# Gathering embeddings in 10 instructions of 128 rows in place of 11 of 117, in a recommendation tower

## The chip, the cores and the metric

The kernel runs on one core of one Trainium2 chip. The metric is device time in microseconds (us); lower is better. Of the kernel before there are three runs; their median is used.

## The reference, cut to what matters

512 samples each have 39 categorical fields. Field f of a sample picks one row of 16 floats from table f. These embeddings go through three cross layers and a small perceptron:

```python
e  = stack([tbl_f[ids[:, f]] for f in range(39)], axis=1)        # (512, 39, 16)
xk = e
for W in (f0, f1, f2):                                            # 39*39x128, 128*39x128, 128*39x128
    z   = einsum('bfd,bgd->bfgd', e, xk).reshape(b, f*g, d)
    cur = einsum('bpd,pm->bmd', z, W)
    outs.append(cur); xk = cur
z = sum(concatenate(outs, axis=1), axis=-1)                       # (512, 384)
h = relu(concatenate([z, dense_ctx], 1) @ W_top1 + b_top1)        # 400 -> 512
h = relu(h @ W_top2 + b_top2)                                     # 512 -> 256
y = h @ W_top3                                                    # (512, 1)
```

## The kernel before

A *chunk* is 32 samples: 32 x 16 = 512 columns (sample, dimension). There are 16 chunks, and each is 4 *tiles* (k = 0 to 3) of 128 columns, 64 tiles in all. Every engine has its own written-out program: body 0, a loop over the middle chunks, and the last chunks. Semaphores tie them together.

**The gather (GpSimd, POOL).** All 39 tables lie behind one another in HBM, and `base` holds the first row of each. One indirect DMA fetches one table row per partition. In `emb` partition s*39 + f is field f of sample group s (3 groups of 11, 11 and 10 samples), and the free index i is the sample in the group: so a chunk takes 11 gathers (`gather`, L366) of 117 rows, the last of 78 because the third group has one sample less. The ids of all chunks are added to `base` once at the start (L419) into `rows_all`; `set_rows` (L358) copies one chunk's 11 columns to `rows_now` or `rows_b`. Chunk 0 is gathered in another order: its first 3 gathers (`HEAD`) hold the 8 samples of tile 0, which is worked on ahead of the rest (`collect_head` on TensorE). Then come the gathers of chunk 1 into `emb_b`, and then body 0.

In body c, POOL gathers chunk c+3 (body 0: chunk 2, and from k = 2 on chunk 3) between its additions. `GATHERS_AT` sets which: gathers 0 and 1 in tile k = 2 (after its last addition), 2 to 4 in k = 3, 5 to 7 in k = 0 of the next body, and 8 to 10 in its k = 1. Body 0 has 7 in k = 0 and 4 in k = 1 for chunk 2. The last chunk's gathers end in body 13; bodies 14 and 15 have none.

**The additions (POOL).** For each tile POOL adds the second layer's parts: `sum4` in L383, L390 (waits for ScalarE's `prod`) and L394 (waits for VectorE's `accd`), then `sum2` in L399 and `x2` in L412. TensorE takes `x2` of tile t in `g_part` (L763), which stands after the last group of tile t+1 in TensorE's order. If `x2` is late, TensorE waits there with everything behind it.

**Through HBM (SyncE, SP).** `store_x0` and `store_rest` write a chunk's embeddings, field by field, twice one below the other, into a DRAM scratch of 2 x 39 rows of 512 floats. `load_x0` reads them back as `spread` (every field three times) and as seven pieces `rot`, each rotated by three fields more (the second copy makes the rotation wrap), and as `x0c` (39 x 512), which TensorE transposes (L752). VectorE multiplies `rot` by `spread` (`form_pairs`, L611): 20 rotations cover all pairs of fields, three per piece, 7 pieces. TensorE weighs each with `w0` (`weigh_pairs`, L742). The result X1 is the first layer.

**The second layer (TensorE).** For each tile 10 groups of three matmuls (L796, L797, L798) multiply X1's tile by `f1`. VectorE (L651) and ScalarE (L513) scale each result by x0 and add. This is most of the time. The third layer and the perceptron follow after the last chunk.

At the start SP loads ids, base, constants and weights, and waits for the 3 head gathers before the second piece of `f1`; then it waits for the other 8 gathers of chunk 0, stores and loads them.

Of the kernel before, what the change touches and what calls it, by code (L numbers as in the profile page):

```python
# [18 lines left out]


# [5 lines left out]
B, F, D, M = 512, 39, 16, 128  # L26
FP = F + 1
TILE = 128
# [10 lines left out]
FULL = CB - (GS - 1) * GPC  # L39
NCH = B // CB  # L40
NT = NCH * TPC
SHIFTS = F // 2 + 1
SPT = 3
# [3 lines left out]
ZMAX = max(ZROWS)  # L47
# [48 lines left out]
def tower_kernel(nc, args, out):  # L96
# [3 lines left out]
    with ctx:  # L100
        def sb(name, shape, dt=fp32):
            return ctx.enter_context(nc.sbuf_tensor(name, shape, dt))
# [9 lines left out]
        mask = sb("mask", [128, TB])  # L112
        base = sb("base", [GROWS, 1], i32)
        w0 = sb("w0", [ZMAX, ZT, M])
# [6 lines left out]

        ids_all = sb("ids_all", [GROWS, NCH, GPC], i32)
        rows_all = sb("rows_all", [GROWS, NCH, GPC], i32)
        rows_now = sb("rows_now", [GROWS, GPC], i32)
        rows_b = sb("rows_b", [GROWS, GPC], i32)
        emb = sb("emb", [GROWS, GPC, D])
        emb_b = sb("emb_b", [GROWS, GPC, D])
        x0t = sb("x0t", [128, TPC, F])
# [51 lines left out]

        scratch_t = nc.dram_tensor("x0_scratch", (2 * F, CHUNK), fp32)
        scratch = scratch_t.ap()
# [68 lines left out]
        POOL_STEPS = AG  # L251
        CONST_DMAS, MLP_DMAS = 2, 7

        def chunks(eng, body):
# [19 lines left out]
        def _(sp):  # L274
            def store_x0(where, before=None):

                if before is not None:
                    sp.wait_ge(x0c_in, before * 16 + 16)
                    sp.wait_ge(spread_in, before * 16 + 16)
                    sp.wait_ge(first_in, before * (16 * FIRST_LOADS) + 16 * FIRST_LOADS)  # L280
                    sp.wait_ge(mid_in, before * (16 * MID_LOADS) + 16 * MID_LOADS)
                    sp.wait_ge(rest_in, before * (16 * REST_LOADS) + 16 * REST_LOADS)
                for s in range(GS):
                    n = GPC if s < GS - 1 else FULL
                    src = where[s * F:(s + 1) * F, 0:n, :].rearrange("f (o i) d -> f o (i d)", o=1)
                    sp.dma_start(bass.AP(tensor=scratch_t, offset=s * GPC * D,
                                         ap=[[CHUNK, F], [F * CHUNK, 2], [1, n * D]]),
                                 src.to_broadcast([F, 2, n * D])).then_inc(scratch_in, 16)

            def store_rest():  # L290

                for s in range(GS):
                    src = emb[s * F:(s + 1) * F, HEAD:GPC, :].rearrange("f (o i) d -> f o (i d)", o=1)
                    sp.dma_start(bass.AP(tensor=scratch_t, offset=(s + 1) * TILE,
                                         ap=[[CHUNK, F], [F * CHUNK, 2], [1, TILE]]),
                                 src.to_broadcast([F, 2, TILE])).then_inc(scratch_in, 16)

            def load_x0(c, before=None):
                sp.wait_ge(scratch_in, c * (16 * GS) + 16 * GS)
# [17 lines left out]
            sp.dma_start(ids_all[:, :, :].rearrange("p c i -> p (c i)"), args["ids"]).then_inc(ids_in, 16)  # L317
            sp.dma_start(base[:, :], args["base"]).then_inc(ids_in, 16)
# [5 lines left out]
            for i, groups in enumerate(W1_PIECES):  # L324
# [4 lines left out]
                sp.dma_start(w1raw[:, cols], args["w1"][:, cols]).then_inc(w1_in[i], 16)  # L329
            sp.wait_ge(emb_in, 16 * (GPC - HEAD))  # L330
            store_rest()
# [25 lines left out]
        def _(pool):  # L357
            def set_rows(c, where, first=False):  # L358

                if not first:  # L360
                    pool.wait_ge(emb_in, c * (16 * GPC) - 16 * (GPC + HEAD))
                    pool.wait_ge(scratch_in, c * (16 * GS))
                nc.gpsimd.tensor_copy(where[:, :], rows_all[:, bass.ds(c, 1), :].rearrange("p o i -> p (o i)")
                                      ).then_inc(rows_set, 1)

            def gather(i, rows, to, landed, short=FULL):  # L366
                n = GROWS if i != short else GROWS - F
                nc.gpsimd.indirect_dma_start(  # L368
                    out=to[0:n, i, :], out_offset=None, in_=args["tables"],
                    in_offset=bass.IndirectOffsetOnAxis(ap=rows[0:n, i:i + 1], axis=0)).then_inc(landed, 16)  # L370

            def body(c, first=False, gathers=(True, True)):

                gathers_at = GATHERS_FIRST if first else GATHERS_AT
                for k in range(TPC):
# [25 lines left out]
                    if first and k == 0:  # L401
                        pool.wait_ge(scratch_in, 16 * GS)
                        pool.wait_ge(head_done, 1)
                        set_rows(2, rows_now, first=True)
                        pool.wait_ge(rows_set, 3)
                    elif k == BEGIN_AT and gathering:
                        set_rows(c + 3, rows_now)
                        pool.wait_ge(rows_set, c + 4)
                    pool.wait_ge(pool_step, t * POOL_STEPS + 4)
# [15 lines left out]
            pool.wait_ge(rows_set, 2)  # L425
            for i in range(GPC):
                gather(i, rows_now, emb, head_in if i < HEAD else emb_in, short=HEAD - 1)
            for i in range(GPC):
# [306 lines left out]
        def _(pe):  # L735
# [81 lines left out]
            def collect_head():  # L817

                for s in range(GS):
                    rows, n = (F * (GS - 1), HEAD) if s < GS - 1 else (GROWS, HEAD - 1)  # L820
                    to = TILE + s * HEAD * D
                    done = nc.tensor.matmul(MISC[0:F, to:to + n * D], ident[0:rows, s * F:(s + 1) * F],
                                            emb[0:rows, 0:n, :].rearrange("p i d -> p (i d)"), start=True, stop=True)
                done.then_inc(head_done, 1)
# [97 lines left out]
def constants(np, sizes):  # L922

    mask = np.zeros((128, TB), np.float32)
    mask[np.arange(128), np.arange(128) // D] = 1.0
    first = np.cumsum([0] + sizes[:-1]).astype(np.int32)

    c_turn = np.zeros((F, TURNS + ZMAX), np.float32)
    at = np.arange(TURNS)
    c_turn[(at // SPT + at % SPT) % F, at] = 1.0  # L930
    c_turn[np.arange(ZMAX) // SPT % F, TURNS + np.arange(ZMAX)] = 1.0
    return {"c_turn": c_turn, "c_mask": mask, "c_ident": np.eye(128, dtype=np.float32), "base": np.tile(first, GS).reshape(GROWS, 1)}

# [52 lines left out]
```

## Time and profile before

| | |
|---|---|
| runs | 669.23, 668.1, 669.87 us; median 669.23 |
| profiled execution | 668.1 us, of it span 666.1 us |
| granted TensorE clock | 0.985 |
| DMA traffic | 45.36 MB, mean 68 GB/s |
| software DMA queue (the gathers) | 5632 packets, 1.31 MB |

The span runs from the first to the last instruction of the profiled execution; 2.0 us lie around it. PE is TensorE's matmuls, PEld its weight loads, DVE VectorE, ACT ScalarE, POOL GpSimd, SPq the queue of SyncE. A busy share is an average over the whole span and says nothing on which engine is late at a given place.

### The profile page before, as it was taken

To read this page: it belongs to the slowest core of one execution; us is meant where nothing else is said; L and a number is where in the kernel's file an instruction comes from. 1 tells how busy PE (TensorE), PEld (TensorE's weight loads), DVE (VectorE), ACT (ScalarE), POOL (GpSimd) and SP (SyncE) were. 2 spreads that over 40 slices of the span, in tenths; PEclk is the share of its full clock that TensorE was granted. 3 is DMA by queue.
4 is the path that set the end of the run, shared out by engine and by line. 5 is a ranking of instruction groups with operands and counts; after the bars stand their busy time and mean duration, and the time that the engine had idled before them with its cause. 6 is when DMAs were issued, how large, how long until landed. Compare 5 with 4: busy or idle time off the path is not lost.

```text
span 666.1 us, 13157 instructions
## 1 busy us (share of the span) xinstructions
PE 641.0 (96%) x2571; PEld 471.4 (71%) x2571; DVE 531.3 (80%) x1691; ACT 430.1 (65%) x1375; POOL 518.0 (78%) x527
## 2 busy tenths in 40 slices
PE   6599999999999999999999899999999999999888
PEld 5466777777777777777777677777777777874663
DVE  2657978888887889798979788788979897975892
ACT  2454677676666767666677666676766667785661
POOL 6768888888888888888888798888888965666330
PEclk8889999999999999999999999999999999998999
DMA  6445404040403122130304040403112030200000
GB/s 196 137 122 189 130 6 139 3 140 2 140 3 120 24 86 57 48 94 21 122 12 131 2 141 2 128 16 88 55 58 85 25 116 6 77 1 0 1 0 0
DMA packets 31648, 45.36 MB, mean 68 GB/s; under 512 B 7081, under 2 KB 14748, under 8 KB 31378
## 3 DMA queue, kind: packets, MB, share of 16 engines
q1 hardware_dynamic: 26002, 43.90, 21.0%
q0 software_dynamic: 5632, 1.31, 2.0%
q8 instruction: 5, 0.08, 0.0%
q14 instruction: 9, 0.07, 0.0%
HBM read 42.65 MB, written 2.52 MB: 68 GB/s over the span
## 4 chain that ended last, share of the span: by engine, by line
PE 81%; POOL 8%; issue 3%; DVE 2%; ACT 2%; DMA 1%; SPq 1%; ACTq 0%; DVEq 0%; POOLq 0%
PE Y L796 20%; PE Y L797 19%; PE Y L798 19%; PE X L742 12%; PE MISC L763 5%; POOL emb L368 5%; DVE w1l L718 2%; PE Y L866 1%; POOL sum L394 1%; PE Y L913 1%; ACT w1h L578 1%; POOL sum L390 1%; PE MISC L752 1%; SPq L308 1%; POOL sum L399 1%
## 5 line engine op out<-in xcount | busy, mean ns | idle before, releaser
L651 DVE SCALAR_TENSOR_TENSOR accd<-Y,x0t,accd 128x128 f32<-128x128 f32 x1216 | 334.9, 342 | 52.7 <-PE Y L798 52.3
L513 ACT ACTIVATE prod<-Y,x0t 128x128 f32<-128x128 f32 x1024 | 290.9, 377 | 60.4 <-PE Y L798 57.6
L796 PE MATMUL Y<-w1h,x1h 128*128 128x512 f32 (+1 forms) x640 | 295.5, 462 | 2.5 <-DVE x1l L687 1.3
L797 PE MATMUL Y<-w1l,x1h 128*128 128x512 f32 (+1 forms) x640 | 247.5, 387 | 0.0
L798 PE MATMUL Y<-w1h,x1l 128*128 128x512 f32 (+1 forms) x640 | 246.8, 386 | 0.0
L368 POOL DMA_INDIRECT emb<-in_tables,rows_now x165 | 165.7, 1004 | 46.5 <-issue 35.4
L796 PEld LDWEIGHTS Y<-w1h,x1h 128*128 128x128 f32 x640 | 120.5, 188 | 48.8 <-DVE accd L651 10.6
L797 PEld LDWEIGHTS Y<-w1l,x1h 128*128 128x128 f32 x640 | 120.8, 189 | 42.7 <-issue 18.3
L798 PEld LDWEIGHTS Y<-w1h,x1l 128*128 128x128 f32 x640 | 120.5, 188 | 24.2
L742 PE MATMUL X<-pairs,w 126*128 126x512 f32 (+1 forms) x224 | 114.0, 594 | 0.4 <-DVE pairs L611 0.4
L483 ACT COPY G<-MISC 128x320 f32 (+1 forms) x64 | 47.5, 742 | 87.1 <-PE MISC L763 86.1
L394 POOL TENSOR_TENSOR sum<-sum,accd 128x512 f32<-128x512 f32 x64 | 82.2, 1284 | 25.8 <-DVE accd L651 21.7
L651 DVE SCALAR_TENSOR_TENSOR accd<-Y,x0t,prod 128x128 f32<-128x128 f32 x256 | 72.1, 344 | 36.8 <-ACT prod L513 27.0
L383 POOL TENSOR_TENSOR sum<-prod 128x512 f32<-128x512 f32 x64 | 82.1, 1283 | 12.1 <-ACT prod L513 11.6
L390 POOL TENSOR_TENSOR sum<-sum,prod 128x512 f32<-128x512 f32 x64 | 83.2, 1300 | 4.3 <-ACT prod L513 1.2
L611 DVE TENSOR_TENSOR pairs<-rot,SPREAD 126x512 f32<-126x512 f32 x105 | 70.9, 676 | 0.0
L399 POOL TENSOR_TENSOR sum<-sum 128x256 f32<-128x256 f32 x64 | 47.1, 735 | 5.0
L742 PEld LDWEIGHTS X<-pairs,w 126*128 126x128 f32 x224 | 42.5, 193 | 9.3 <-DVE pairs L611 1.4
L763 PE MATMUL MISC<-diag,x 128*128 128x320 f32 x128 | 46.3, 443 | 2.5 <-POOL x L412 2.4
L463 ACT ACTIVATE diag<-x0t,mask 32x156 f32<-32x156 f32 x128 | 46.9, 412 | 0.9
L718 DVE TENSOR_TENSOR w1l<-G,w1h 128x512 fp32r<-128x512 f32 x39 | 33.2, 921 | 8.8 <-ACT w1h L578 8.7
L763 PEld LDWEIGHTS MISC<-diag,x 128*128 128x128 f32 x128 | 22.6, 191 | 20.2 <-POOL x L412 12.9
(103 smaller groups left out, 316.4 us busy)
## 6 DMA issues: line engine op xcount, KB each, us to landing
rot<-x_scratch SPq DMA_DIRECT2D x105, 252.0 KB
spread<-x_scratch SPq DMA_DIRECT2D x15, 252.0 KB
emb<-in_tables,rows_now POOLq DMA_INDIRECT x165, 4.7
w<-in_w SPq DMA_DIRECT2D x1, 2496.0 KB, 12.0
x_scratch<-emb SPq DMA_DIRECT2D x28, 53.6 KB
rot<-x_scratch SPq DMA_DIRECT2D x7, 189.0 KB
x0c<-x_scratch SPq DMA_DIRECT2D x15, 78.0 KB
G<-in_w SPq DMA_DIRECT2D x1, 1024.0 KB, 5.0
```

The source lines that it names most:

```text
L368: nc.gpsimd.indirect_dma_start(out=to[0:n, i, :], out_offset=None, in_=args["tables"], in_offset=bass.IndirectOffsetOnAxis(ap=rows[0:n, i: ...
L383: nc.gpsimd.tensor_tensor(sum4[:, :], prod[:, par, 1, :], prod[:, par, 2, :], ALU.add).then_inc(pool_step, 1)
L390: nc.gpsimd.tensor_tensor(sum4[:, :], sum4[:, :], prod[:, par, 3, :], ALU.add).then_inc(pool_step, 1)
L394: nc.gpsimd.tensor_tensor(sum4[:, :], sum4[:, :], accd[:, par, :, :].rearrange("p a m -> p (a m)"), ALU.add).then_inc(pool_step, 1)
L513: done = nc.scalar.activation(prod[:, par, a, i * M:(i + 1) * M], Y[(k * NG + g) % NY][:, i * M:(i + 1) * M], ACT.Copy, scale=x0t[:, k, f: ...
L611: nc.vector.tensor_tensor(pairs[0:rows, z % NZ, cols], rot[0:rows, z, cols], other[0:rows, cols], ALU.mult).then_inc(pairs_ready, 1)
L651: nc.vector.scalar_tensor_tensor(out=acc, in0=src, scalar=x0t[:, k, f:f + 1], in1=other, op0=ALU.mult, op1=ALU.add).then_inc(acc_step, 1)
L742: nc.tensor.matmul(X1[:, cols], w0[0:rows, z, :], pairs[0:rows, z % NZ, cols], start=(z == 0), stop=(z == ZT - 1)).then_inc(pairs_used, 1)
L763: nc.tensor.matmul(MISC[:, 0:FP * TB], x2[:, k % 2, :], diag[:, k, :, :].rearrange("p b f -> p (b f)"), start=True, stop=True).then_inc(g_ ...
L796: nc.tensor.matmul(out_y, x1h[:, here], w1h[:, cols], start=True, stop=False)
L797: nc.tensor.matmul(out_y, x1h[:, here], w1l[:, cols], start=False, stop=False)
L798: nc.tensor.matmul(out_y, x1l[:, here], w1h[:, cols], start=False, stop=True).then_inc(y_done, 1)
```

## The change

The embeddings get a dummy 40th field (its ids are 0 and its base is 0; it gets no weight). The 32 samples of a chunk are now 3 groups of 10 and 2 spare samples. 3 x 40 = 120 partitions hold the groups. The 8 partitions left hold the spare ones: partition 120 + j has fields 5j to 5j + 4, two samples each, along the free index. So a chunk is 10 gathers of 128 rows. Chunk 0 keeps 11 gathers (8 samples in 3, the other 24 in 8), of 120 rows, the third of 80.

- `base` is 128 x 10 in place of 117 x 1, since the spare partitions need another base in each column.
- Chunk 0's row numbers are added first (128 x 11) and gathered directly from `rows_all` (`gather_first`, no copy). The rest (128 x 150) is added between the third and the fourth gather, then `set_rows` for chunk 1.
- `GATHERS_AT`'s last range in k = 1 is now 8 to 9, for each chunk. In body 0 it is 6 in k = 0 and 4 in k = 1.
- The stores are three of 40 rows x 2 x 160 floats, and two more (one for each copy) of 8 x 5 x 32 floats; `load_x0` of chunks 1 to 15 and `set_rows` wait for all five. Chunk 0's stores stay three (40 rows in place of 39).
- The scratch has 2 x 40 rows. The rotation runs over 40 fields: 21 rotations, still 7 pieces, and the weights and `c_turn` are laid out for it.

```diff
-GPC = -(-CB // GS)
+GPC = CB // GS
+SPARE = CB - GS * GPC
+GPC0 = -(-CB // GS)
-GATHERS_FIRST = [range(0, 7), range(7, GPC), range(0, 2), range(2, 5)]
+GATHERS_FIRST = [range(0, 6), range(6, GPC), range(0, 2), range(2, 5)]
-GROWS = GS * F
+GROWS = GS * FC
+FPS = GPC // SPARE
+SROWS = FC // FPS
-SHIFTS = F // 2 + 1
+SHIFTS = FC // 2 + 1
...
                 for s in range(GS):
-                    n = GPC if s < GS - 1 else FULL
-                    src = where[s * F:(s + 1) * F, 0:n, :].rearrange("f (o i) d -> f o (i d)", o=1)
+                    src = where[s * FC:(s + 1) * FC, 0:GPC, :].rearrange("f (o i) d -> f o (i d)", o=1)
...
+                for copy in range(2):
+                    sp.dma_start(bass.AP(tensor=scratch_t, offset=copy * FC * CHUNK + GS * GPC * D,
+                                         ap=[[FPS * CHUNK, SROWS], [CHUNK, FPS], [1, SPARE * D]]),
+                                 where[GROWS:128, 0:GPC, :].rearrange("j (f i) d -> j f (i d)", f=FPS)
+                                 ).then_inc(scratch_in, 16)
...
-            def gather(i, rows, to, landed, short=FULL):
-                n = GROWS if i != short else GROWS - F
+            def gather(i, rows, to, landed):
                 nc.gpsimd.indirect_dma_start(
-                    out=to[0:n, i, :], out_offset=None, in_=args["tables"],
-                    in_offset=bass.IndirectOffsetOnAxis(ap=rows[0:n, i:i + 1], axis=0)).then_inc(landed, 16)
+                    out=to[:, i, :], out_offset=None, in_=args["tables"],
+                    in_offset=bass.IndirectOffsetOnAxis(ap=rows[:, i:i + 1], axis=0)).then_inc(landed, 16)
+
+            def gather_first(i):
+                n = GROWS if i != HEAD - 1 else GROWS - FC
+                nc.gpsimd.indirect_dma_start(
+                    out=emb[0:n, i, :], out_offset=None, in_=args["tables"],
+                    in_offset=bass.IndirectOffsetOnAxis(ap=rows_all[0:n, i:i + 1], axis=0)
+                ).then_inc(head_in if i < HEAD else emb_in, 16)
...
             pool.wait_ge(ids_in, 32)
-            nc.gpsimd.tensor_tensor(rows_all[:, :, :].rearrange("p c i -> p (c i)"),
-                                    ids_all[:, :, :].rearrange("p c i -> p (c i)"),
-                                    base[:, :].to_broadcast([GROWS, NCH * GPC]), ALU.add).then_inc(rows_ready, 1)
+            nc.gpsimd.tensor_tensor(rows_all[:, 0:GPC0], ids_all[:, 0:GPC0], base[:, 0:1].to_broadcast([128, GPC0]),
+                                    ALU.add).then_inc(rows_ready, 1)
             pool.wait_ge(rows_ready, 1)
-            set_rows(0, rows_now, first=True)
+            for i in range(HEAD):
+                gather_first(i)
+            nc.gpsimd.tensor_tensor(
+                rows_all[:, GPC0:NIDS].rearrange("p (c i) -> p c i", i=GPC),
...
+            for i in range(HEAD, GPC0):
+                gather_first(i)
+            pool.wait_ge(rows_ready, 2)
             set_rows(1, rows_b, first=True)
```

## Rows read from the trace of the kernel before

**Rows 1.** The page: busy us of each engine (share of span) and instructions.
```profile
PE 641.0 (96%) x2571; PEld 471.4 (71%) x2571; DVE 531.3 (80%) x1691; ACT 430.1 (65%) x1375; POOL 518.0 (78%) x527
```

**Rows 2.** Waits of PE: who for whom, us in total, times, longest.
```profile
PE MISC L752 <- DMA x0c<-x_scratch: 7.3, 1, 7.3
...
PE MISC L763 <- POOL x L412: 2.4, 2, 1.7
```

**Rows 3.** Timeline of POOL, start: start us, us, instruction, idle before.
```profile
3.18 0.48 POOL L419 TENSOR_TENSOR rows_all<-ids_all,base 117x176 int32<-117x176 int32 x1 [2.73 <-DMA base<-in_base]
...
4.36 1.17 POOL L368 DMA_INDIRECT emb<-in_tables,rows_now  x1 [0.32 <-POOL rows_b L363]
...
7.13 0.96 POOL L368 DMA_INDIRECT emb<-in_tables,rows_now  x1 [0.30 <-issue]
```

**Rows 4.** Timeline of SP's queue, chunk 0 and chunk 4.
```profile
21.03 1.19 SPq L294 DMA_DIRECT2D x_scratch<-emb  x3
23.43 0.95 SPq L303 DMA_DIRECT2D spread<-x_scratch  x1
...
133.71 1.19 SPq L286 DMA_DIRECT2D x_scratch<-emb  x3
136.26 0.83 SPq L303 DMA_DIRECT2D spread<-x_scratch  x1
```

**Rows 5.** The chain of waits, 40 to 90 us: start us, us, what.
```profile
42.38 1.26 POOL sum L394
...
67.83 1.28 POOL sum L394
...
81.87 0.46 POOL x L412
```

**Rows 6.** Timelines of DVE (62 to 68 us) and PE (80.6 to 83.2).
```profile
63.66 1.89 DVE L651 SCALAR_TENSOR_TENSOR accd<-Y,x0t,accd 128x128 f32<-128x128 f32 x7
...
80.68 1.02 PE L742 MATMUL X<-pairs,w 126*128 126x512 f32 x2
82.38 0.81 PE L763 MATMUL MISC<-diag,x 128*128 128x320 f32 x2 [0.67 <-POOL x L412]
```

**Rows 7.** Timeline of POOL in body 2, tiles k = 2 and 3.
```profile
139.09 1.29 POOL L394 TENSOR_TENSOR sum<-sum,accd 128x512 f32<-128x512 f32 x1 [0.40 <-DVE accd L651]
...
141.14 0.19 POOL L363 COPY rows_now<-rows_all 117x11 int32 x1
...
153.08 0.45 POOL L412 TENSOR_TENSOR x<-sum 128x128 f32<-128x128 f32 x1
```

**Rows 8.** Timeline of PE at `g_part` of tiles 11 (k = 3) and 12.
```profile
153.23 0.59 PE L742 MATMUL X<-pairs,w 126*128 126x512 f32 x1
153.66 0.74 PE L763 MATMUL MISC<-diag,x 128*128 128x320 f32 x2
153.99 0.64 PE L796 MATMUL Y<-w1h,x1h 128*128 128x512 f32 x1
...
163.56 0.70 PE L763 MATMUL MISC<-diag,x 128*128 128x320 f32 x2
163.86 0.63 PE L796 MATMUL Y<-w1h,x1h 128*128 128x512 f32 x1
```

**Rows 9.** Timeline of POOL, 366 to 374 us, and PE after it.
```profile
368.65 1.00 POOL L368 DMA_INDIRECT emb<-in_tables,rows_now  x1 [0.18 <-issue]
372.68 1.00 POOL L368 DMA_INDIRECT emb<-in_tables,rows_now  x1 [3.04 <-issue]
...
379.12 0.81 PE L763 MATMUL MISC<-diag,x 128*128 128x320 f32 x2 [1.73 <-POOL x L412]
```

**Rows 10.** Stretches of one chunk, with and without gathers; busy us (count) each.
```profile
503.27:538.92 35.65, 35.65 (x147) 26.70 (x147) 30.31 (x103) 24.62 (x82) 30.47 (x31) 1.00 0.22 66
538.92:574.48 35.56, 35.56 (x148) 26.78 (x147) 30.31 (x103) 24.61 (x82) 20.17 (x21) 1.00 0.15 49
```

**Rows 11.** The gather's line: duration in ns, min, median, max.
```profile
L368 POOL DMA_INDIRECT emb<-in_tables,rows_now x165: 952/996/1787, 4.4 to 525.3; - x165
```

More of the change, by code:

```diff
@@ L21 @@
+import itertools
 from contextlib import ExitStack
@@ L27 @@
 FP = F + 1
+FC = F + 1
 TILE = 128
@@ L112, in tower_kernel @@
         mask = sb("mask", [128, TB])
-        base = sb("base", [GROWS, 1], i32)
+        base = sb("base", [128, GPC], i32)
         w0 = sb("w0", [ZMAX, ZT, M])
@@ L120, in tower_kernel @@
         wt3 = sb("wt3", [128, H2 // 128])
[L122 to L127, printed above, removed]
+        ids_all = sb("ids_all", [128, NIDS], i32)
+        rows_all = sb("rows_all", [128, NIDS], i32)
+        rows_now = sb("rows_now", [128, GPC], i32)
+        rows_b = sb("rows_b", [128, GPC], i32)
+        emb = sb("emb", [128, GPC0, D])
+        emb_b = sb("emb_b", [128, GPC, D])
         x0t = sb("x0t", [128, TPC, F])
@@ L178, in tower_kernel @@
         H2P = [Y[3], Y[4]]
-        scratch_t = nc.dram_tensor("x0_scratch", (2 * F, CHUNK), fp32)
+        scratch_t = nc.dram_tensor("x0_scratch", (2 * FC, CHUNK), fp32)
         scratch = scratch_t.ap()
@@ L252, in tower_kernel @@
         CONST_DMAS, MLP_DMAS = 2, 7
+        STORES = GS + 2
         def chunks(eng, body):
@@ L315, in load_x0 @@
                 sp.dma_start(x0c[:, lo:CHUNK], scratch[0:F, lo:CHUNK]).then_inc(x0c_in, 16)
-            sp.dma_start(ids_all[:, :, :].rearrange("p c i -> p (c i)"), args["ids"]).then_inc(ids_in, 16)
+            sp.dma_start(ids_all[:, :], args["ids"]).then_inc(ids_in, 16)
             sp.dma_start(base[:, :], args["base"]).then_inc(ids_in, 16)
@@ L360, in set_rows @@
                 if not first:
[L361 to L363 removed]
+                    pool.wait_ge(emb_in, c * (16 * GPC) - 16 * (2 * GPC - GPC0 + HEAD))
+                    pool.wait_ge(scratch_in, c * (16 * STORES) - 16 * (STORES - GS))
+                nc.gpsimd.tensor_copy(where[:, :], rows_all[:, bass.ds(c * GPC + (GPC0 - GPC), GPC)]
                                       ).then_inc(rows_set, 1)
[L366 to L367 removed]
+            def gather(i, rows, to, landed):
                 nc.gpsimd.indirect_dma_start(
[L369 to L370 removed]
+                    out=to[:, i, :], out_offset=None, in_=args["tables"],
[6 more added lines that the diff above has]
+                ).then_inc(head_in if i < HEAD else emb_in, 16)
             def body(c, first=False, gathers=(True, True)):
@@ L418, in _ @@
             pool.wait_ge(ids_in, 32)
-            nc.gpsimd.tensor_tensor(rows_all[:, :, :].rearrange("p c i -> p (c i)"),
-                                    ids_all[:, :, :].rearrange("p c i -> p (c i)"),
-                                    base[:, :].to_broadcast([GROWS, NCH * GPC]), ALU.add).then_inc(rows_ready, 1)
+            nc.gpsimd.tensor_tensor(rows_all[:, 0:GPC0], ids_all[:, 0:GPC0], base[:, 0:1].to_broadcast([128, GPC0]),
+                                    ALU.add).then_inc(rows_ready, 1)
             pool.wait_ge(rows_ready, 1)
-            set_rows(0, rows_now, first=True)
+            for i in range(HEAD):
+                gather_first(i)
+            nc.gpsimd.tensor_tensor(
+                rows_all[:, GPC0:NIDS].rearrange("p (c i) -> p c i", i=GPC),
+                ids_all[:, GPC0:NIDS].rearrange("p (c i) -> p c i", i=GPC),
+                base[:, :].rearrange("p (o i) -> p o i", o=1).to_broadcast([128, NCH - 1, GPC]),
+                ALU.add).then_inc(rows_ready, 1)
+            for i in range(HEAD, GPC0):
+                gather_first(i)
+            pool.wait_ge(rows_ready, 2)
             set_rows(1, rows_b, first=True)
-            pool.wait_ge(rows_set, 2)
-            for i in range(GPC):
-                gather(i, rows_now, emb, head_in if i < HEAD else emb_in, short=HEAD - 1)
+            pool.wait_ge(rows_set, 1)
             for i in range(GPC):
@@ L819, in collect_head @@
                 for s in range(GS):
-                    rows, n = (F * (GS - 1), HEAD) if s < GS - 1 else (GROWS, HEAD - 1)
+                    rows, n = (FC * (GS - 1), HEAD) if s < GS - 1 else (GROWS, HEAD - 1)
                     to = TILE + s * HEAD * D
-                    done = nc.tensor.matmul(MISC[0:F, to:to + n * D], ident[0:rows, s * F:(s + 1) * F],
+                    done = nc.tensor.matmul(MISC[0:F, to:to + n * D], ident[0:rows, s * FC:s * FC + F],
                                             emb[0:rows, 0:n, :].rearrange("p i d -> p (i d)"), start=True, stop=True)
@@ L925, in constants @@
     mask[np.arange(128), np.arange(128) // D] = 1.0
-    first = np.cumsum([0] + sizes[:-1]).astype(np.int32)
+    first = np.cumsum([0] + sizes).astype(np.int32)
+    first[F] = 0
+    base = np.concatenate([np.tile(first, GS).reshape(GROWS, 1).repeat(GPC, axis=1),
+                           first.reshape(SROWS, FPS).repeat(SPARE, axis=1)])
     c_turn = np.zeros((F, TURNS + ZMAX), np.float32)
     at = np.arange(TURNS)
-    c_turn[(at // SPT + at % SPT) % F, at] = 1.0
-    c_turn[np.arange(ZMAX) // SPT % F, TURNS + np.arange(ZMAX)] = 1.0
-    return {"c_turn": c_turn, "c_mask": mask, "c_ident": np.eye(128, dtype=np.float32), "base": np.tile(first, GS).reshape(GROWS, 1)}
+    for at, f in itertools.chain(enumerate((at // SPT + at % SPT) % FC),
+                                 enumerate(np.arange(ZMAX) // SPT % FC, start=TURNS)):
+        if f < F:
+            c_turn[f, at] = 1.0
+    return {"c_turn": c_turn, "c_mask": mask, "c_ident": np.eye(128, dtype=np.float32), "base": base}
 def kernel(**inputs):
@@ L946 @@
     for s in range(SHIFTS):
-        f = _np.arange(F)
+        f = _np.arange(FC if 2 * s < FC else s)
+        g = (f + s) % FC
+        f, g = f[(f < F) & (g < F)], g[(f < F) & (g < F)]
         rows = f * SPT + s % SPT
-        w0a[rows, s // SPT] = w0[f, (f + s) % F]
+        w0a[rows, s // SPT] = w0[f, g]
         if s:
-            w0b[rows, s // SPT] = w0[(f + s) % F, f]
-    ids = _np.zeros((GS, F, NCH, GPC), a["ids"].dtype)
-    by_chunk = a["ids"].reshape(NCH, CB, F).transpose(2, 0, 1)
+            w0b[rows, s // SPT] = w0[g, f]
+    by_chunk = _np.concatenate([a["ids"], _np.zeros((B, FC - F), a["ids"].dtype)], axis=1)
+    by_chunk = by_chunk.reshape(NCH, CB, FC).transpose(2, 0, 1)
+    ids_first = _np.zeros((128, GPC0), a["ids"].dtype)
+    ids_later = _np.zeros((128, NCH - 1, GPC), a["ids"].dtype)
     for s in range(GS):
-        part = by_chunk[:, :, s * GPC:(s + 1) * GPC]
-        ids[s, :, :, 0:part.shape[2]] = part
-    ids[:, :, 0, :] = 0
-    for s in range(GS):
+        rows = slice(s * FC, (s + 1) * FC)
         n = HEAD if s < GS - 1 else HEAD - 1
-        ids[s, :, 0, 0:n] = by_chunk[:, 0, s * HEAD:s * HEAD + n]
-        ids[s, :, 0, HEAD:] = by_chunk[:, 0, (s + 1) * TB:(s + 2) * TB]
+        ids_first[rows, 0:n] = by_chunk[:, 0, s * HEAD:s * HEAD + n]
+        ids_first[rows, HEAD:] = by_chunk[:, 0, (s + 1) * TB:(s + 2) * TB]
+        ids_later[rows] = by_chunk[:, 1:, s * GPC:(s + 1) * GPC]
+    spare = by_chunk[:, 1:, GS * GPC:].reshape(SROWS, FPS, NCH - 1, SPARE)
+    ids_later[GROWS:] = spare.transpose(0, 2, 1, 3).reshape(SROWS, NCH - 1, GPC)
+    ids = _np.concatenate([ids_first, ids_later.reshape(128, (NCH - 1) * GPC)], axis=1)
     tables = [a[f"tbl_{f}"] for f in range(F)]
@@ L967 @@
     arrays.update({
-        "ids": ids.reshape(GROWS, NCH * GPC),
+        "ids": ids,
         "w0a": w0a.reshape(ZMAX, ZT * M), "w0b": w0b.reshape(ZMAX, ZT * M),
```

22 lines of the change are left out of this document (11 added, 11 removed).

## The prediction

> **What bounds the kernel now.** I read four views in this order: the page's busy times, the waits of PE, the chain of waits, and then the timelines of POOL and PE around `g_part`. The page says PE 641.0 us busy of 666.1, POOL 518.0 [rows 1]. So the kernel is PE's, and only a gap in PE's work is worth time. The waits of PE name two that touch this change: 7.3 us for `x0c` of chunk 0, once, and 2.4 us for `x2`, in two places [rows 2]. POOL has the gathers, so the question is at which `g_part` it is late. Where TensorE is not kept waiting, `g_part` starts 0.43 us after the start of the weighing matmul ahead of it, as in tile 11 at 153.23 and 153.66 [rows 8]. I compared the end of each `x2` with the start of its `g_part`, tile by tile. In a chunk of the loop `x2` of k = 3 ends 0.13 us ahead of `g_part` (153.08 + 0.45 = 153.53 against 153.66) [rows 7, 8]; those of k = 0 and k = 1 end some 0.85 ahead and that of k = 2 some 2.85. So POOL is nearly, and not quite, as slow as PE. The loop's tightest place is k = 3, the tile with three gathers after the two of k = 2.
>
> Three stalls come from POOL. The first is tile 3's, at 82.38: the pair of weighing matmuls started at 80.68, so `g_part` was due at 80.68 + 0.86 = 81.54 and is 0.84 late [rows 6]. The second is at 379.12, some 1.9 us, after a gather before which POOL stood still for 3.04 us in place of 0.30 [rows 3, 9]. A small echo of some 0.25 us follows a chunk later. The third is a trickle: after tile 11's `g_part` the next matmul starts 0.33 us on, after tile 12's 0.30 [rows 8]. The weight load waits there for `x2`.
>
> **Start.** Today POOL adds all ids from 3.18 and issues its first gather at 4.36, 1.18 us later [rows 3]. In the change there is an addition over 11 columns, which I price as the 11-column copy, 0.19 [rows 7], and the 0.32 us ahead of the gather [rows 3]: 0.51. The first gather, and so the third, comes 0.67 us earlier. Behind the third stands the addition over 150 columns: 0.48 x 150/176 = 0.41 us [rows 3]. It replaces a gap of 0.30 by about 0.02 + 0.41 + 0.18 (the idle time between an addition and a gather) [rows 3, 9], so 0.31 is given back. The last gather of chunk 0 then starts 0.67 - 0.31 = 0.36 us earlier than today. That gather sets the path: its landing releases the store at 21.03, the stores' landing releases `spread` at 23.43, seven `rot` and `x0c` follow, and PE waits for `x0c` [rows 2, 4]. DVE's pairs of chunk 0 hang on the same loads, so all behind moves along. The head comes 0.67 us earlier, but PE then stands waiting for `x0c` anyway: nothing. The `base` DMA has the same count of rows within a tenth, 40 bytes in place of 4: between 0 and 0.1, taken as 0. The three stores have 40 rows in place of 39. From issue to the next step three stores take 2.40 us with 128 floats a row and 2.55 with up to 176 [rows 4], so one row more costs between 0 and 0.15; I take 0.05. Start: 0.3 us gained (0.0 to 0.4).
>
> The Trainium skill, in "DMA: Bandwidth & Descriptors", section "Why a DMA increments its semaphore by 16 and not by 1", says that a DMA's slowest dimension picks the number of DMA engines, the largest number up to 16 that divides it: 13 for 39 rows, 10 for 40. By that rule the stores get slower: the 1.23 us between the last store's issue and `spread` (21.03 + 1.19 to 23.43) [rows 4] would be at most 4/3 as long, 0.41 us more, and the start would gain nothing. No row of before has a DMA of 40 rows, so the trace can't say.
>
> **Tile 3's stall.** From 42.38 (L394 of tile 0, released by DVE) to the end of `x2` at 82.33 the chain of waits lies on POOL [rows 5]. On this stretch the change removes one gather: 1.00 + 0.30 = 1.30 us. What is late next? L394 of tile 2 needs DVE's sums, which are done at 63.66 + 1.89 = 65.55 [rows 6]. It starts at 67.83 today [rows 5] and would at 66.53: still POOL's. So tile 3's `x2` ends at 82.33 - 1.30 = 81.03, before the 81.54 at which PE is ready. The stall of 0.84 goes.
>
> **The loop.** The gather that goes stands in k = 1. In k = 2 POOL has nothing between L383 and L394, catches up and waits 0.40 us for DVE's `accd` at 139.09 [rows 7]. There DVE, which follows PE, sets the time, so the 1.30 us become idle time there. That is why I give the loop nothing for the gather saved, though POOL sheds 20 us of work over the run. From 139.09 to `x2` of k = 3 there are still five gathers, now of 128 rows. What does a gather cost by its rows? The third, of 78 rows, took 0.96 [rows 3]; the median, of 117, took 0.996 and the shortest (all of 78) 0.952 [rows 11]. That is some 0.043 us for 39 rows, 0.012 for 11 more. Five make 0.06 us in each of bodies 1 to 12, and since the slack there is used up (the trickle), PE feels all of it: 12 x 0.06 = 0.7 us lost. The bounds: 0 if a gather takes steps of 16 rows (117 and 128 are both eight), and 0.094 each if it grows in proportion, which the row of 78 contradicts (it would be 0.66). On the gain's side, a whole chunk without gathers is 0.09 us shorter, 35.56 against 35.65 [rows 10], so ten gathers instead of eleven can't give over 12 x 0.09 = 1.1. I take 0.7 lost, nearest to the rows.
>
> **The long pause.** The gather after 3.04 us of idle time is the 128th of the program (3 + 8, then 11 for chunk 1 and each later one). The place of a round number suggests something that is emptied or filled anew after so many. In the new order the 128th is gather 6 of chunk 12, again in k = 0. Same place, same slack, same 1.9 us: nothing.
>
> **Stores and waits.** Two more store issues on SP take 0.4 us each (1.19 for three) [rows 4]. The last gather before them comes 1.3 earlier. `set_rows` waits for their landing at k = 2, and today has about 5 us in hand there (`spread`, which waits for the same landing, is issued at 136.26, `set_rows` runs at 141.14) [rows 4, 7]. The loads of the next chunk are wanted later still. Hidden; without that cover it would be 0.8 us a chunk, 10 us. Rotation over 40 fields keeps 7 pieces of the same size: nothing on PE, DVE or ACT.
>
> **Sum**, on the profiled execution of 668.1 us (span 666.1): -0.3 - 0.84 + 0.7 = -0.4, so 667.7. The median of the runs is 1.1 above that execution, so as a median 668.8.
>
> **Rivals.** (1) The trickle is the loop's real bound and the pause moves to where POOL has slack. For it: the shorter chunk without gathers, and a slack of 2.1 us in k = 1 after the change. Against: POOL waits for DVE in every k = 2. Then the 0.7 isn't lost, 1.1 is gained, and the stall of 1.9 and its echo go: -0.3 - 0.84 - 1.1 - 2.15 = -4.4, 664.8 as a median. (2) Slower: a gather of 128 rows costs clearly more than one of 117. It decides in one place, the five gathers between `accd` of k = 2 and `x2` of k = 3, where there is no slack, and costs 60 times the growth. Above 1.14/60 = 0.019 us a gather the change loses, above 0.052 by over 0.3%. At 0.094 it is 60 x 0.094 = 5.6 lost: 668.1 - 1.14 + 5.6 = 672.6, as a median 673.7. For it: k = 3 has only 0.13 us. Against: 78 rows at 0.96. (3) The pause comes after so many rows and not so many gathers. Before it 116 gathers of 117 and 11 of 78 had been issued, 14,430 rows. Chunk 0 now has 10 x 120 + 80 = 1,280; (14,430 - 1,280)/128 = 103 more make the 114th gather wait, gather 2 of chunk 11, in k = 3. There the whole 2.74 us counts where 1.9 + 0.25 did: 0.6 slower, 669.4. The Trainium skill ("DMA: Bandwidth & Descriptors", section "SWDGE vs HWDGE vs iDMA") has GpSimd append a descriptor pair per piece moved to rings in SBUF, which speaks for a count by rows. (4) It does what it says, but the start gains nothing and the gathers cost nothing more: 667.3, as a median 668.4.
>
> **Chances.** Forecast with (3) and (4), all within 0.3% (2.0 us, about what a measurement of this kernel can tell from no change): 0.70. Rival 1 and parts of it: 0.17. Rival 2 and what else makes POOL or the loads late: 0.13. The medians of three runs scatter over 1.8 us, so a little of the middle falls out on the fast side: faster 0.2, same 0.68, slower 0.12. The likeliest's own range is 667.3 to 669.8; over the rivals, 666.0 to 671.0.
>
> **What would show it.** First gather at about 3.7, the last of chunk 0 0.36 us earlier than before, PE's wait for `x0c` ending at 33.0 in place of 33.30. No wait of PE for `x2` near 82. POOL's wait for `accd` at L394 in k = 2 grown from 0.40 towards 1.7: then the gather saved is idle. `x2` of k = 3 no longer ahead of PE: the gap after `g_part` at 0.35 to 0.4 in place of 0.33. A gather's median at 1.008. One pause of 3 us at the 128th gather; at the 114th, rival 3. I am wrong if the median gather is over 1.03, if L394 in k = 2 doesn't wait for DVE, or if PE waits for `spread`, `rot` or `x0c` in any later chunk.

## The result, and the profile after

The changed kernel is slower: 670.36 us median of 15 runs, against 667.93 us for 15 runs of the kernel before. The ratio of the two sets of runs is 1.0061, with a 95% interval of 1.0042 to 1.008, some 4 us; the medians alone lie 2.4 us apart. Two of the 15 runs of the changed kernel took over 677 us, at a granted clock of 0.977 where the others had 0.985 to 0.987. Forecast was no change, 668.8 with a range to 671.0, and a chance of 0.12 for slower. The forecast started from a median of 669.23 of three runs, 1.3 above that of the 15.

The page after, with the span and the busy times that answer to [rows 1]:

```profile
span 671.0 us, 13160 instructions
PE 645.4 (96%) x2571; PEld 472.8 (70%) x2571; DVE 530.9 (79%) x1691; ACT 430.3 (64%) x1375; POOL 496.8 (74%) x512
```

POOL has shed 21 us and PE has gained 4.4 with the same 2571 matmuls. That is odd at once: nothing was added to PE. The waits of PE after, in answer to [rows 2] (who for whom, us in total, times, longest):

```profile
PE MISC L775 <- DMA x0c<-x_scratch: 8.8, 1, 8.8
...
PE MISC L786 <- POOL x L429: 2.0, 1, 2.0
```

The wait for `x2` near 82 us is gone: only the one after the long pause is left. So PE did not lose the time waiting. I laid the starts of the 64 `g_part` of both traces side by side. After tile 4 the changed kernel is 1.54 us ahead; then it loses 0.09 us with every tile, evenly, and the gathers' place in the chunk makes no difference. The stretches of one chunk, with and without gathers, in answer to [rows 10] (duration, then busy us and count of PE, PEld, DVE, ACT, POOL, granted clock, DMA share, GB/s):

```profile
506.99:542.93 35.94, 35.94 (x147) 26.84 (x147) 30.31 (x103) 24.61 (x82) 28.95 (x30) 1.00 0.25 69
542.93:578.88 35.95, 35.95 (x147) 26.84 (x147) 30.32 (x103) 24.62 (x82) 20.19 (x21) 1.00 0.13 42
```

The second line is the one to look at. There is no gather in it before or after, the counts are the same but for one matmul, the granted clock is 1.00 in both, and it takes 35.95 in place of 35.56. In the second layer, matmuls of 512 columns that follow each other start 0.2328 us apart in place of 0.2288 (the *pitch* from here on: means of some 1300 such distances between 90 and 600 us). Timelines of before and after, tile by tile, don't show it to the eye; the mean of a stretch does.

The places of the forecast, in order: the start on POOL, SP's queue and PE; tile 3's `g_part`; POOL in body 2, k = 2 and 3, and PE's `g_part` of tile 11 [rows 3 to 8]:

```profile
2.92 0.20 POOL L436 TENSOR_TENSOR rows_all<-ids_all,base 128x11 int32<-128x11 int32 x1 [2.47 <-DMA base<-in_base]
3.45 1.15 POOL L384 DMA_INDIRECT emb<-in_tables,rows_all  x1 [0.32 <-POOL rows_all L436]
...
20.44 1.11 SPq L305 DMA_DIRECT2D x_scratch<-emb  x3
22.80 0.96 SPq L314 DMA_DIRECT2D spread<-x_scratch  x1
...
33.31 0.54 PE L775 MATMUL MISC<-ident,x0c 39*128 39x39 f32 x3 [8.76 <-DMA x0c<-x_scratch]
```
```profile
80.00 1.02 PE L765 MATMUL X<-pairs,w 126*128 126x512 f32 x2
80.86 0.70 PE L786 MATMUL MISC<-diag,x 128*128 128x320 f32 x2
...
135.39 1.28 POOL L407 TENSOR_TENSOR sum<-sum,prod 128x512 f32<-128x512 f32 x1 [1.05 <-ACT prod L536]
137.97 1.30 POOL L411 TENSOR_TENSOR sum<-sum,accd 128x512 f32<-128x512 f32 x1 [1.30 <-DVE accd L674]
...
151.65 0.46 POOL L429 TENSOR_TENSOR x<-sum 128x128 f32<-128x128 f32 x1
...
152.77 0.70 PE L786 MATMUL MISC<-diag,x 128*128 128x320 f32 x2
153.07 0.63 PE L819 MATMUL Y<-w1h,x1h 128*128 128x512 f32 x1
```

Tile 3's `g_part` follows 0.86 us after the pair of weighing matmuls: no stall. POOL now waits 1.30 us for `accd` in k = 2 (0.40 before), and 1.05 us for ScalarE's `prod` just ahead of it, where it went straight on before. And `x2` of k = 3 ends 0.66 us ahead of `g_part` (151.65 + 0.46 against 152.77), where it was 0.13: the slack grew. The gather's line says why (ns, min, median, max), in answer to [rows 11]:

```profile
L378 POOL DMA_INDIRECT emb<-in_tables,rows_now x140: 940/945/993, 44.3 to 527.0; - x140
```

Gathers of 128 rows take 0.945 us where 117 took 0.996. The long pause is there too, now ahead of the 135th gather and in k = 3 [rows 9]:

```profile
432.19 0.96 POOL L378 DMA_INDIRECT emb<-in_tables,rows_now  x1 [0.16 <-issue]
436.25 0.94 POOL L378 DMA_INDIRECT emb<-in_tables,rows_now  x1 [3.10 <-issue]
...
442.50 0.81 PE L786 MATMUL MISC<-diag,x 128*128 128x320 f32 x2 [2.00 <-POOL x L429]
442.90 0.64 PE L819 MATMUL Y<-w1h,x1h 128*128 128x512 f32 x1
443.38 0.58 PE L820 MATMUL Y<-w1l,x1h 128*128 128x512 f32 x1
443.75 0.63 PE L821 MATMUL Y<-w1h,x1l 128*128 128x512 f32 x1
```
```profile
442.00:448.00 6.00, 5.50 (x15) 4.01 (x16) 1.73 (x6) 4.21 (x13) 5.23 (x6) 0.72 0.04 3
```

After standing 2.0 us PE runs at the lower of its two clock levels (1.2 GHz): its matmuls start some 0.43 us apart until 447, and the granted clock of 442 to 448 is 0.72. That cost another 1.5 us: from tile 4 to tile 60 this profile takes 504.0 us, and that of the same kernel in changed_again, where the clock stays up, 502.5. It doesn't happen in each run, and it is one source of the scatter.

### The profile page after: what moved, and what is told of

Its sections match the earlier page's. It is cut to its first block, busy times and chain, and to the rows that moved or that the text cites. A ratio compares the mean times of both kernels' runs of the same rounds, so it can differ in the third digit from the quotient of the medians.

```text
span 671.0 us, 13160 instructions
## 1 busy us (share of the span) xinstructions
PE 645.4 (96%) x2571; PEld 472.8 (70%) x2571; DVE 530.9 (79%) x1691; ACT 430.3 (64%) x1375; POOL 496.8 (74%) x512
## 4 chain that ended last, share of the span: by engine, by line
PE 88%; DVE 3%; POOL 2%; ACT 2%; issue 2%; DMA 1%; SPq 1%; ACTq 0%; DVEq 0%; POOLq 0%
PE Y L819 21%; PE Y L821 21%; PE Y L820 21%; PE X L765 14%; PE MISC L786 5%; DVE w1l L741 2%; POOL emb L384 2%; PE Y L889 1%; PE Y L936 1%; ACT w1h L601 1%; PE MISC L775 1%; SPq L319 1%; ACT prod L536 1%; PE SPREAD L889 1%; PE X L889 1%
## 5 line engine op out<-in xcount | busy, mean ns | idle before, releaser
L821 PE MATMUL Y<-w1h,x1l 128*128 128x512 f32 (+1 forms) x640 | 249.6, 390 | 0.0
L378 POOL DMA_INDIRECT emb<-in_tables,rows_now x140 | 133.6, 954 | 37.1 <-issue 24.8
```

The costliest lines, as they stand in the source:

```text
L378: nc.gpsimd.indirect_dma_start(out=to[:, i, :], out_offset=None, in_=args["tables"], in_offset=bass.IndirectOffsetOnAxis(ap=rows[:, i:i + ...
L821: nc.tensor.matmul(out_y, x1l[:, here], w1h[:, cols], start=False, stop=True).then_inc(y_done, 1)
```

## The experiments

**What moved in SBUF.** Tiles are laid out in the order of the `sb(...)` lines, each rounded up to 32 bytes a partition. The change makes `base` wider (w0 to wt3 move up by 32 bytes) and `ids_all`, `rows_all` and `emb_b` narrower (x0t to out0 move down by 96). So x1h, which holds TensorE's weights of the second layer, comes 128 bytes nearer to w1h, the operand streamed past them: 90240 bytes in place of 90368. Unused tiles (`pad`) let each be moved by itself. In the table, "over 256" is what is left of the distance from w1h to x1h, divided by 256; "x1h moved" is how far x1h itself lies from its place in the kernel before, what is left over multiples of 256; the chunk is the one without gathers.

| run | x1h over 256 | other tiles over 256 | x1h moved | pitch, us | chunk, us |
|---|---|---|---|---|---|
| before | 0 | 0 | 0 | 0.2288 | 35.56 |
| before_shifted | 0 | 0 | 32 | 0.2288 | 35.58 |
| before_w1_shifted | 32 | 32 | 64 | 0.2329 | 36.01 |
| before_distance_64 | 64 | 64 | 64 | 0.2331 | 35.99 |
| before_distance_128 | 128 | 128 | 128 | 0.2327 | 35.96 |
| after, changed_again | 128 | 128 | 160 | 0.2328 | 35.95, 35.94 |
| changed_shifted_back | 128 | 128 | 192 | 0.2325 | 35.95 |
| changed_distance_restored | 0 | 0 | 32 | 0.2289 | 35.58 |
| distance_plus_256 | 0 | 0 | 32 | 0.2289 | 35.58 |
| changed_x1_alone_moved | 0 | 128 | 32 | 0.2299 | 35.64 |
| all_but_x1_moved | 128 | 0 | 160 | 0.2325 | 35.96 |

("Other tiles" are accd, prod, x2, diag and G, all moved alike.) The weighing matmuls, of 512 columns too but with other tiles, start 0.432 to 0.433 us apart (median) in every one of these runs.

**changed_again**: the changed kernel, unedited.

> The changed kernel as it is, beside the kernel before on the same chip. Theory A (addresses): the wider base table moves every large SBUF tile from a multiple of 64 bytes to 32 bytes past one, and TensorE's 512-column matmuls of the second layer then start 0.234 us apart in place of 0.229: the same pitch must show here, and some 2.5 to 4 us more than before. Theory B (that one profile fell on a slower chip or moment): pitch back at 0.229 and a time within 1 us of before. Theory C (the 128-row gathers or the longer stores disturb TensorE's reads): pitch 0.234 here too.

Measured: 670.96 us, ratio 1.006 (1.004 to 1.008), pitch 0.2328. Theory B falls: the pitch belongs to the kernel and not to the chip or the moment.

**changed_shifted_back** and **before_shifted**, 32 bytes behind base:

```diff
         base = sb("base", [128, GPC], i32)          # before_shifted: [GROWS, 1]
+        pad = sb("pad", [128, 8])
```

> The changed kernel with 32 unused bytes a partition behind base, so that w0, w1h, w1l, rot, pairs, x1h, x1l and G lie at multiples of 64 again; nothing else is different. Theory A: pitch back at 0.229, about 5 us less than the changed kernel (some 60 tiles x 0.09 us), so 665 to 666 and 1.5 to 2.5 us below the kernel before. Theory B: as the changed kernel run beside it, whichever that is. Theory C: no difference from the changed kernel, pitch 0.234.

> The kernel before with 32 unused bytes a partition behind base: every large tile from w0 on lies 32 bytes past a multiple of 64, the gathers and stores are those of before. Theory A: pitch 0.234 and about 5 us more than before, 672 to 674. Theories B and C: same as before within 1 us.

Measured: 670.54 us with the tiles back at multiples of 64 bytes, ratio to before 1.0042 (1.002 to 1.0063), pitch 0.2325; and 667.99 for the kernel before with all of them 32 bytes past one, ratio 1.000 (0.9983 to 1.0017), pitch 0.2288. Theory A as I had it, alignment to 64 bytes, misses both times.

**before_w1_shifted**:

```diff
         base = sb("base", [GROWS, 1], i32)
+        pad = sb("pad", [128, 8])
...
         wt3 = sb("wt3", [128, H2 // 128])
+        pad2 = sb("pad2", [128, 8])
```

> The kernel before with 32 bytes behind base and 32 more behind wt3: only w0, w1h, w1l, w2 and three small tables are shifted, while rot, pairs, x1h, x1l, accd, prod, diag and G lie at multiples of 64. Theory A with the streamed operand as the cause (w1h and w1l, 512 columns each): all of the 5 us, pitch 0.234. Theory A with the weights (x1h, x1l) or another engine's tiles as the cause: nothing, pitch 0.229. Theories B and C: nothing.

Measured: 672.68 us, ratio 1.0085 (1.0065 to 1.0105), pitch 0.2329. The same code as before_shifted but for 32 bytes behind wt3, and slower by 0.85%. It has the old gathers and the old stores, so theory C falls too: addresses alone do it. A distance between tiles fits all of these runs, and that gave the next four. It is not the only reading that fits, here or in the whole table. Going by x1h's own address, the fast layouts have it moved by 0 or 32 bytes over a multiple of 256, the slow ones by 64, 128, 160 or 192. No run moves w1h and x1h together by some 128 bytes, which would tell the two readings apart.

**changed_distance_restored** (128 bytes), and **distance_plus_256** (384 bytes):

```diff
         wt3 = sb("wt3", [128, H2 // 128])
+        pad = sb("pad", [128, 32])                  # distance_plus_256: [128, 96]
```

> The changed kernel with 128 unused bytes a partition behind wt3, so that x1h lies a whole number of 256 bytes from w1h again (it was 240 - 112 = 128 over); w1h stays where the change put it. Theory A2 (what counts is the distance between TensorE's tiles w1h and x1h, or the tiles that moved with x1h, by multiples of 256 bytes; the three layouts with distance 0 over a multiple had 0.2288 or would, the three with 32 or 128 over had 0.2325 to 0.2329): pitch 0.2288, 4.5 to 5 us less than the changed kernel, 665 to 666.5, so 1 to 2 below the kernel before. Theory A3 (something else that the layouts share by chance): pitch stays 0.2328, 670 to 671.

Measured: 665.11 us, against 667.75 of the kernel before beside it: ratio 0.9958 (0.9941 to 0.9976). Pitch 0.2289. Its chunk without gathers:

```profile
537.49:573.07 35.58, 35.58 (x148) 26.78 (x148) 30.30 (x103) 24.66 (x82) 20.24 (x21) 1.00 0.16 48
```

So the change as such makes the kernel faster by 0.42%, and the layout that comes with it makes it slower by more.

> The changed kernel with 384 unused bytes behind wt3 in place of 128: x1h lies 90624 bytes from w1h, 256 more than the one good distance so far (90368). If the distance counts by multiples of 256: pitch 0.2288. If only that one distance is good, or a multiple of 512 or more counts: 0.2325 or more.

Measured: pitch 0.2289, chunk 35.58, one time of 666.41. A distance of 90624 is as good as 90368; those 32, 64 and 128 bytes over a multiple of 256 are all bad. Other remainders were not tried.

**changed_x1_alone_moved** and **all_but_x1_moved**:

```diff
+        pad = sb("pad", [128, 32])     # all_but_x1_moved: this, and one more behind wt3
         x1h = sb("x1h", [128, CHUNK], f32r)
         x1l = sb("x1l", [128, CHUNK], f32r)
+        pad2 = sb("pad2", [128, 32])
```

> The changed kernel with 128 unused bytes ahead of x1h and 128 more behind x1l: only x1h and x1l come to a distance of a multiple of 256 bytes from w1h; accd, prod, x2, diag, G and the tiles ahead of x1h stay 128 over. If it is x1h and x1l as weights against w1h and w1l as the streamed operand: pitch 0.2288. If it is TensorE against the tiles that VectorE, ScalarE or GpSimd read and write (x0t, accd, prod): pitch stays at 0.2328.

> The counterpart of the run in which x1h and x1l alone moved (pitch 0.2299): all tiles from x0t to out0 get the distance of the kernel before from w1h, save x1h and x1l, which stay 128 bytes over. If weights against streamed operand carry most: pitch 0.2315 to 0.2328. If the tiles of VectorE, ScalarE and GpSimd carry most: 0.229 to 0.230.

Measured: pitch 0.2299 and chunk 35.64 with x1h and x1l alone at the old distance, 0.2325 and 35.96 with all the others there and these two not:

```profile
537.37:573.01 35.64, 35.64 (x147) 26.77 (x147) 30.30 (x103) 24.62 (x82) 20.16 (x21) 1.00 0.14 44
```
```profile
542.40:578.36 35.96, 35.96 (x147) 26.82 (x147) 30.32 (x103) 24.65 (x82) 20.20 (x21) 1.00 0.14 44
```

Of the 0.37 us a chunk, 0.31 comes back with x1h and x1l alone, and nothing with the rest alone. So it is the place of TensorE's weights, x1h and x1l, that costs the time. Whether what counts is their distance from the streamed operand or their own address is not shown. The last 0.06 is not attributed.

**before_distance_128** and **before_distance_64**, the kernel before with 128 and 64 bytes behind wt3:

```diff
         wt3 = sb("wt3", [128, H2 // 128])
+        pad = sb("pad", [128, 32])                  # before_distance_64: [128, 16]
```

> The kernel before with 128 unused bytes behind wt3: w1h stays, and all from x0t to out0 moves by 128 bytes, the distance that the change gives. Theory A2: pitch 0.2325 to 0.2330 and the profiled time 3 to 5 us over before. Theory A3: 0.2288.

> The kernel before with 64 unused bytes behind wt3. If the distance counts by multiples of 64: pitch 0.2288. If by multiples of 128 or 256: 0.2325 to 0.2330.

Measured: pitch 0.2327 and 0.2331; single times of 668.87 and 671.41, beside a median of 667.75 for the kernel before. The pitch is as forecast. The first time is only 1.1 over, less than the 3 to 5 I expected: this run's start came some 2 us earlier than the one of before (its first `g_part` at 50.19 against 52.46), and its end (from the last `g_part`) took 55.2 us and not 56.7. The end is a matter of the clock: in the profile of before the granted clock of 609 to 613 us is 0.57, in this one that of 611 to 615 is 1.00. A single time can't carry such a verdict; the pitch can. The chunk without gathers, with the old code and the new distance:

```profile
540.41:576.37 35.96, 35.96 (x148) 26.85 (x148) 30.31 (x103) 24.68 (x82) 20.23 (x21) 1.00 0.15 47
```

**gathers_by_rows**, from changed_distance_restored:

```diff
-            def gather(i, rows, to, landed):
+            def gather(i, rows, to, landed, full=False):
+                n = 128 if full or to is emb_b else [128, 127, 120, 117, 112, 104, 96, 80, 78, 64][i]
                 nc.gpsimd.indirect_dma_start(
-                    out=to[:, i, :], out_offset=None, in_=args["tables"],
+                    out=to[0:n, i, :], out_offset=None, in_=args["tables"],
...
```

> The changed kernel with the distance restored; from chunk 3 on, gathers 0 to 9 fetch 128, 127, 120, 117, 112, 104, 96, 80, 78 and 64 rows, the others are left out. What the prediction had: 0.0011 us a row, 128 at 1.008 and 64 at 0.94. Against it: 128 rows take 0.945 and 117 took 0.996. If a count that 16 divides is the cheap case: 128, 112, 96, 80 and 64 at 0.91 to 0.95, the others 0.03 to 0.06 above the line through them.

Measured, medians of 13 each in us: 128 rows 1.00 (the first after a copy, where the ordinary kernel has 0.99 too; there 0.944 behind another gather and 0.964 behind an addition), 127: 2.56, 120: 1.00, 117: 1.00, 112: 0.94, 104: 0.98, 96: 0.95, 80: 0.92, 78: 0.96, 64: 0.93. One chunk of it in the timeline of POOL, gathers 0 to 5 and 8:

```profile
104.66 1.00 POOL L380 DMA_INDIRECT emb<-in_tables,rows_now  x1
105.97 2.56 POOL L380 DMA_INDIRECT emb<-in_tables,rows_now  x1 [0.30 <-issue]
110.05 1.00 POOL L380 DMA_INDIRECT emb<-in_tables,rows_now  x1 [0.19 <-DVE accd L676]
111.36 1.00 POOL L380 DMA_INDIRECT emb<-in_tables,rows_now  x1 [0.31 <-issue]
112.66 0.94 POOL L380 DMA_INDIRECT emb<-in_tables,rows_now  x1 [0.30 <-issue]
119.02 0.98 POOL L380 DMA_INDIRECT emb<-in_tables,rows_now  x1 [0.18 <-issue]
...
128.00 0.96 POOL L380 DMA_INDIRECT emb<-in_tables,rows_now  x1 [0.17 <-issue]
```

Counts divisible by 16 are the cheap ones, at 0.92 to 0.95 from 64 to 128 rows. Part of what the others show above that is their place: the gathers of 120, 104 and 78 rows come right behind an addition, and there a gather of 128 rows takes 0.02 us more too (0.964 against 0.944 in the changed kernel). Without that, 120, 117, 104 and 78 rows cost some 0.02 to 0.05 more, and 127, a prime, costs 1.6 us more. The Trainium skill ("DMA: Bandwidth & Descriptors", "Why a DMA increments its semaphore by 16 and not by 1") says that the number of engines is the largest up to 16 that divides the rows, so 16 for 128, 13 for 117 and 1 for 127. It has no price of a gather by that number; the order measured here fits it. The same rule gives 10 engines for the stores' 40 rows against 13 for 39, but those were no slower: three stores and their landing took 22.80 - 20.44 = 2.36 us, where [rows 4] has 2.40. This kernel's time of 683.54 comes from the 127-row gather in k = 2, since the slack of k = 3 is used up: PE stands 1.2 us in each chunk with gathers, and such a chunk takes 37.04 us in place of 35.45. Over 12 chunks that is 19 us, about the whole difference. It leaves most of the rows of a chunk unfetched and serves for these durations alone.

**pause_in_slack**, from changed_distance_restored:

```diff
-GATHERS_AT = [range(5, 8), range(8, GPC), range(0, 2), range(2, 5)]
-GATHERS_FIRST = [range(0, 6), range(6, GPC), range(0, 2), range(2, 5)]
+GATHERS_AT = [range(3, 6), range(6, GPC), range(0, 1), range(1, 3)]
+GATHERS_FIRST = [range(0, 6), range(6, GPC), range(0, 1), range(1, 3)]
```

> The changed kernel with the distance restored, and each chunk's ten gathers placed as 1, 2, 3 and 4 (in k = 2, 3, 0, 1) in place of 2, 3, 3 and 2. In all runs so far the pause of some 3.1 us came before the 128th gather (11 of 117 rows a chunk) or the 135th (10 of 128), which is gather 3 of chunk 13, in k = 3, where x2 is 0.66 us ahead, and PE stood 2.0 to 2.3 us. If the pause belongs to the count of gathers, it now falls in k = 0, where two gathers fewer ahead of it leave POOL 3 us ahead: the stall goes or is below 0.5, 2 to 3 us less than with the distance restored alone, 662.5 to 663.5. If it belongs to a place in time or to tile k = 3, the pause comes elsewhere and the gain is 0 to 1.

Measured: 661.14 us against 667.86 beside it, ratio 0.9907 (0.9879 to 0.9934). The pause is still ahead of the 135th gather, now the first of k = 0 and 2.07 us (an addition lies ahead of it), and PE's waits have no `x2` left. POOL, and PE's next `g_part`:

```profile
433.02 1.28 POOL L401 TENSOR_TENSOR sum<-prod 128x512 f32<-128x512 f32 x1
436.37 0.96 POOL L379 DMA_INDIRECT emb<-in_tables,rows_now  x1 [2.07 <-issue]
```
```profile
444.93 1.02 PE L766 MATMUL X<-pairs,w 126*128 126x512 f32 x2
445.79 0.43 PE L787 MATMUL MISC<-diag,x 128*128 128x320 f32 x1
```

444.93 + 0.86 = 445.79: `g_part` is on time. This version beats both kernels. The gain was more than forecast (662.5 to 663.5). From tile 4 to tile 60 the profile takes 494.9 us, where changed_distance_restored took 497.6 and distance_plus_256, with a spell at the lower clock behind the pause, 499.2. So in these profiles the pause's new place is worth 2.7 us, and 4.3 against the one in which a spell followed.

## Why the prediction was wrong, point by point

**The step that failed is the last of "Stores and waits": "Rotation over 40 fields keeps 7 pieces of the same size: nothing on PE, DVE or ACT."** I priced PE's work by its instructions, which are the same, and did not ask where its operands lie. The wider `base` and the narrower id tables and `emb_b` moved x1h, 128 bytes against w1h, and that costs 0.37 us a chunk. From tile 4 to tile 35 the kernels at the old distance take 275.0 us (before) and 274.8 (changed_distance_restored), the changed one 277.7: 2.9 over 31 tiles, 6.0 over 64. That is the whole loss and more. No rival had it. It was shown by moving the tiles alone, in both kernels. The measured median still lies within the stated range, near its top, and that is luck: the range went up that far mainly for dearer gathers, and they were cheaper.

**The loop** had its sign wrong. I took 0.012 us more for 128 rows than for 117, by a line through 78 and 117 rows; it is 0.05 less. Both of my points were counts that 16 doesn't divide (0.96 and 1.00), so the line could not show what 128 does. Rival 2 (rows in proportion) was further off in the same direction. The five gathers shrank by 0.25, `x2` of k = 3 was 0.66 us ahead and not 0.13, and the trickle of [rows 8] went (0.30 us from `g_part` to the next matmul, where it was 0.33). In place of 0.7 lost, some 0.3 was gained between tiles 4 and 35.

**Tile 3's stall** went, as forecast: from tile 2's to tile 4's `g_part` it is 18.80 us in changed_distance_restored and 19.73 before, 0.9 less.

**The start** was right in its parts and gave nothing in the end. The first gather starts 0.8 us earlier, on the average of the runs, and `x0c` is issued 0.4 us earlier (29.37 against 29.79). But the first `g_part` comes at 51.56 on the average of eight runs of the changed order and at 51.53 of five of the old one. It scatters over 2.3 us, more than the gain.

**The gather saved in k = 1** turned into idle time on POOL in k = 2, as forecast: the wait for `accd` grew from 0.40 to 1.30. It did not reach 1.7 because POOL now waits for ScalarE's `prod` as well, 1.05 us at the addition ahead. It isn't the slower pitch: in changed_distance_restored, with the pitch of before, the two waits are 1.28 and 1.02.

**The pause** comes again, but not at the 128th gather nor at the 114th of rival 3: at the 135th in every run of 128 rows, at the 128th in every run of 117, and at the 74th in gathers_by_rows. So it depends on what the gathers carry, neither on their number, nor on time, nor on their place: moved to another tile it stayed the 135th. Rows alone don't fit (14,430 and 17,024 before it), and what is counted stays open. In k = 3 it makes PE stand 2.0 to 2.4 us, in k = 0 1.4 to 1.9; and in four of the seven profiles of the changed kernel with it in k = 3 a spell at the lower clock followed, in one of five with it in k = 0.

**The sum.** Layout +6.0, tile 3 -0.9, loop some -0.4 over all chunks, start 0: 4.7, where 4 us (2.8 to 5.3) were measured by the ratio and 2.4 between the medians. The longer stand at the pause, some 0.5 us, is not in this sum. The change at the old distance measured -2.8 us (-1.6 to -3.9); what I can name is -1.3 of it. Part of the rest goes with the clock. Of the runs side by side, those with a granted clock of 0.987 differ by 1.5 us (665.05, mean of 8, against 666.51, mean of 5), those with 0.985 by 2.0. In the profiles the end from the last `g_part` takes 56.8 us in four (the granted clock falls in it to 0.57 over 4 us) and 55.1 to 55.2 in the other ten, with old and new distances in both groups. That is 1.6 us of scatter, and it parts the profile of before from that of changed_distance_restored. Whether the change makes such a spell rarer is open; the single times of either kernel scatter over more than that (663.73 to 666.61 and 665.66 to 670.57).

## What to carry to other kernels

When a change resizes any tile, compare the addresses of the hot operands, and the mean distance between PE's matmuls in a stretch with nothing else in it, before blaming what the change is about. Here 128 bytes in the place of the weights against the streamed operand were worth 0.9% of the kernel. Before you extend a cost along a line, ask whether its points are of the same kind: 128 rows were cheaper than 117, and the cheap counts were those that 16 divides. And a rare pause should be put where the engine that waits for it has slack: that took the ratio to before from 0.9958 to 0.9907, as much as the gathers saved had given.

## What the runs showed of the hardware

- TensorE's matmuls of 512 columns with weights from x1h or x1l and the streamed operand from w1h or w1l start 0.2288 to 0.2289 us apart when x1h and the tiles behind it lie a multiple of 256 bytes from w1h (two distances, four layouts), 0.2299 when only x1h and x1l do, and 0.2325 to 0.2331 when x1h is 32, 64 or 128 bytes over, at a granted clock of 1.00 in all. In these runs x1h's own address separates fast from slow as well.
- An indirect gather behind another one takes 0.92 to 0.95 us of POOL for 64, 80, 96, 112 or 128 rows, 1.00 for 117 and 2.56 for 127; behind an addition it takes 0.96 for 78 or 128 rows, 0.98 for 104 and 1.00 for 120.
- Once in a program, POOL stands for some 3 us ahead of a gather, at the same gather in each run of a kernel.
- In twelve profiles TensorE stood 1.4 to 2.4 us at the pause. In five of them, with stalls of 1.9 to 2.4 us, it then ran at the lower clock level for some 4 us (granted clock 0.72 over 6 us), its matmuls 0.43 us apart.
